# One slot of a fused decoder layer re-ordered: scores two pairs ahead behind attend, key groups ahead of it, the softmax half a pair later

### What does this kernel compute?

```python
x = layernorm(x + attn(x, key_params, value_params))          # gelu(x K^T), normalised, times V
q, k, v = x @ Wq, context @ Wk, context @ Wv                  # 16 heads of 64
x = layernorm(x + softmax(q k^T / 8) v @ Wo + bo)             # cross attention, the part of the change
e = argmax(x @ Wr + br); gate = softmax(x @ Wr + br)[e]
x = layernorm(x + gate * (gelu(x @ W1[e] + b1[e]) @ W2[e] + b2[e]))
```

### Which lines change?

The lists of a slot are re-ordered on PE, ACT, DVE and POOL; no operation is added or taken away. On PE the scores of pair p+2 stand directly behind `attend(p)`, where those of pair p+1 opened the slot; all key groups of an even pair stand ahead of `attend` and its value groups behind it; three groups stand between the transposes and `attend`, where there were two. On DVE the slot now ends with max and subtract of pair p+2 and starts with sum, reciprocal and normalise of pair p+1; the layer norm of this pair comes behind these. ACT's exponentials open the slot. POOL's copy of `x1t` runs a pair earlier. The last two value groups run inside slot 13, and the scores of pair 1 inside the opening.

```diff
-        even = [(1, KEYS, 4), (1, VALUES, 0), (1, KEYS, 5), (1, KEYS, 6), (1, KEYS, 7), (1, VALUES, 2),
-                (1, VALUES, 1), (1, VALUES, 3)]
-        odd = [g for i in range(4) for g in ((1, VALUES, 4 + i), (2, KEYS, i))]
+        even = [(1, KEYS, 4 + i) for i in range(4)] + [(1, VALUES, i) for i in (0, 2, 1, 3)]
+        odd = [(2, KEYS, 0), (1, VALUES, 4), (2, KEYS, 1), (1, VALUES, 6),
+               (1, VALUES, 5), (2, KEYS, 2), (1, VALUES, 7), (2, KEYS, 3)]
...
 # POOL, slot
-                x1t_copy(p + 2, s)
+                if not last:
+                    x1t_copy(p + 3, s + 1)
                 rstd(p)
...
 # PE, slot
-                cross_scores(p + 1, s + 1)
                 kz(0)
+                prob_transposes(p, s, last)
                 if not (isinstance(p, int) and p == 0):
                     ranks(p - 1)
-                prob_transposes(p, s, last)
                 if isinstance(p, int) and p == PADDED:
                     expert_counts(PADDED)
-                kz(1, 2)
+                if last and s == 1:
+                    kz(1)
+                else:
+                    kz(1, 2, 3)
                 attend(p, s)
-                kz(3)
-                kz(4, 5, 6)
+                cross_scores(p + 2, s + 2)
                 if last and s == 1:
-                    cross_scores(NT - 1, 3)
+                    kz(2, 3)
+                else:
+                    kz(4, 5)
                 x2_transpose(p, j)
-                kz(7)
+                kz(6, 7)
                 router_logits(p)
...
 # ACT, slot
+                exps(p + 1)
+                kz(0)
+                prob_copy(p)
                 if not (isinstance(p, int) and p == 0):
                     gate_exp(p - 1)
-                kz(0)
-                prob_copy(p)
-                exps(p + 1)
                 kz(1, 2, 3)
...
 # DVE, slot
-                maxes(p + 1)
                 if not first:
                     read_ranks(p - 1)
-                subtract_max(p + 1)
...
-                z_at(0)
+                sums(p + 1)
+                if s % 2 == 1:
+                    z_at(0)
+                reciprocals(p + 1)
+                normalise(p + 1)
                 if not first:
                     finish_row(p - 1, (s - 1) % 2)
-                sums(p + 1)
-                add_x1(p)
-                reciprocals(p + 1)
-                stats2(p)
                 if s % 2 == 1:
-                    z_at(1)
-                norm2(p, s)
-                normalise(p + 1)
-                if s % 2 == 0:
                     z_at(1)
                 if s % 2 == 0 and not last:
                     split_ctx(n + 2, (s // 2) % 2)
-                if last and s == 1:
-                    maxes(NT - 1)
-                    subtract_max(NT - 1)
+                add_x1(p)
+                stats2(p)
+                norm2(p, s)
+                maxes(p + 2)
+                if s % 2 == 0:
+                    z_at(0)
+                subtract_max(p + 2)
+                if s % 2 == 0:
+                    z_at(1)
                 choose(p)
```

More of the change, by code:

```diff
@@ L495, in _ @@
             pl.wait_ge(x1t_all_ok, NB)
+            x1t_copy(2, 0)
             for s in range(4):
@@ L500, in _ @@
                     slot(4 * i + s, s)
-            slot(NT - 4, 0, last=True)
+            slot(NT - 4, 0)
             slot(NT - 3, 1, last=True)
@@ L742, in kz @@
                     for place, g in places(s, last):
-                        if place in at and not (last and s == 1 and place >= 2):
+                        if place in at:
                             slot_group(p, s, n, place, g, last)
-                cross_scores(p + 1, s + 1)
                 kz(0)
+                prob_transposes(p, s, last)
                 if not (isinstance(p, int) and p == 0):
                     ranks(p - 1)
-                prob_transposes(p, s, last)
                 if isinstance(p, int) and p == PADDED:
                     expert_counts(PADDED)
-                kz(1, 2)
+                if last and s == 1:
+                    kz(1)
+                else:
+                    kz(1, 2, 3)
                 attend(p, s)
-                kz(3)
-                kz(4, 5, 6)
+                cross_scores(p + 2, s + 2)
                 if last and s == 1:
-                    cross_scores(NT - 1, 3)
+                    kz(2, 3)
+                else:
+                    kz(4, 5)
                 x2_transpose(p, j)
-                kz(7)
+                kz(6, 7)
                 router_logits(p)
@@ L769, in _ @@
             for n in range(9, OPEN):
+                if n == 15:
+                    cross_scores(1, 1)
                 if n == 12:
@@ L783, in _ @@
             ranks(NT - 3)
-            for place, g in places(1, True)[2:]:
-                slot_group(NT - 3, 1, NT // 2 - 2, place, g, last=True)
             pe.wait_ge(sub_ok, NT)
@@ L955, in _ @@
             slot(NT - 3, 1, NT // 2 - 2, last=True)
-            prob_copy(NT - 2)
             exps(NT - 1)
             gate_exp(NT - 3)
-            for place, g in places(1, True)[2:]:
-                kz_copy(OPEN + 8 * (NT - 3) + place, kz_of(place), (NT // 2 - 1) % 2, g)
+            prob_copy(NT - 2)
             prob_copy(NT - 1)
@@ L1244, in _ @@
             opening_part(6)
+            maxes(1)
+            subtract_max(1)
             opening_part(7)
@@ L1253, in _ @@
             sums(NT - 1)
+            reciprocals(NT - 1)
             read_ranks(NT - 3)
-            reciprocals(NT - 1)
             normalise(NT - 1)
```

### What does the profiler show before the change?

The page is one execution under the profiler, slowest core; times in us unless marked ns, Lnnn a source line. Parts: engine busy times, 40 slices in busy tenths (PEclk is TensorE's granted clock), DMA queues, the critical chain, the costliest instruction groups (busy, mean ns, idle before and its releaser), DMA issues.

```text
span 296.9 us, 6951 instructions
## 1 busy us (share of the span) xinstructions
PE 273.0 (92%) x2144; PEld 217.3 (73%) x2144; DVE 224.2 (76%) x747; ACT 206.3 (69%) x513; POOL 90.3 (30%) x148
## 2 busy tenths in 40 slices
PE   7996999999999999999999999999797689999950
PEld 2796998778778777777768777777555359999940
DVE  2456896897988888888888888888895627888860
ACT  2894539688978978978978978978645236666630
POOL 4014454001112202202202202202203203898884
PEclk9999999999999999999999999999999599999995
DMA  3999210000000000000000000000270021212110
GB/s 105 374 407 403 54 29 0 2 0 2 13 12 10 26 0 11 23 2 9 26 0 9 6 3 9 9 1 11 74 227 12 19 53 31 75 51 66 48 33 7
DMA packets 12877, 16.74 MB, mean 56 GB/s; under 512 B 1693, under 2 KB 10527, under 8 KB 12592
## 3 DMA queue, kind: packets, MB, share of 16 engines
q1 hardware_dynamic: 11456, 13.98, 14.0%
q0 software_dynamic: 1248, 2.14, 2.3%
q10 hardware_dynamic: 144, 0.26, 0.3%
HBM read 11.61 MB, written 5.22 MB: 57 GB/s over the span
## 4 chain that ended last, share of the span: by engine, by line
PE 62%; POOL 13%; DVE 8%; issue 7%; DMA 4%; ACT 3%; POOLq 1%; SPq 0%; DVEq 0%; ACTq 0%
PE b L678 9%; PE b L713 9%; PE b L624 6%; POOL out L513 6%; PE b L632 5%; PE b L625 5%; PE b L626 5%; PE b L634 5%; PE b L633 5%; POOL kp_all L522 5%; PE b L690 4%; PE b L595 1%; PE b L574 1%; DMA keyt_in<-in_keyt 1%; PE b L811 1%
## 5 line engine op out<-in xcount | busy, mean ns | idle before, releaser
L332 ACT ACTIVATE z_all<-b 64x256 f32<-64x256 f32 x184 | 69.4, 377 | 6.7 <-PE b L634 3.4
L474 POOL DMA_INDIRECT routed_rows<-row,posi x16 | 16.8, 1048 | 119.1 <-DVE posi L1189 118.8
L897 ACT ACTIVATE kp_all<-b 128x512 f32<-128x512 f32 x64 | 37.6, 595 | 17.6 <-PE b L626 15.9
L624 PE MATMUL b<-ctxt_hi,a_hi 96*128 96x256 f32 x128 | 39.6, 310 | 0.4 <-DVE split L1089 0.4
L625 PE MATMUL b<-ctxt_lo,a_hi 96*128 96x256 f32 x128 | 36.0, 282 | 0.0
L626 PE MATMUL b<-ctxt_hi,a_lo 96*128 96x256 f32 x128 | 35.9, 281 | 0.0
L978 ACT ACTIVATE kp_all<-b,kp_all 128x128 f32<-128x128 f32 x92 | 26.3, 369 | 13.1 <-PE b L811 13.1
L332 DVE COPY z_all<-b 64x256 f32<-64x256 f32 x72 | 29.8, 413 | 5.2 <-PE b L634 4.3
L678 PE MATMUL b<-kp_all,x1t 128*64 128x512 f32 x128 | 31.0, 605 | 1.8 <-POOL x1t L460 1.5
L713 PE MATMUL b<-z_all,pt_sb 128*64 128x128 f32 x512 | 31.5, 276 | 0.4 <-ACT pt_sb L918 0.3
L713 PEld LDWEIGHTS b<-z_all,pt_sb 128*64 128x64 f32 x512 | 27.7, 137 | 4.7 <-issue 2.2
(11 more groups left out here) (140 smaller groups left out, 570.6 us busy)
## 6 DMA issues: line engine op xcount, KB each, us to landing
ew_all<-in_experts SPq DMA_DIRECT2D x1, 2576.0 KB, 15.8
routed_rows<-pad_row SPq DMA_DIRECT2D x8, 264.0 KB, 3.1
w_all<-in_w SPq DMA_DIRECT2D x1, 2048.0 KB, 20.7
kp_all<-routed_rows SPq DMA_DIRECT2D x23, 66.0 KB, 1.8
x_in<-in_x SPq DMA_DIRECT2D x2, 512.0 KB, 5.7
x1t_all<-in_xt SPq DMA_DIRECT2D x3, 256.0 KB, 4.1
ctxt<-in_ctxt SPq DMA_DIRECT2D x8, 96.0 KB, 2.4
z_all<-in_wqt SPq DMA_DIRECT2D x1, 512.0 KB, 6.9
```

The costliest lines, as they stand in the source:

```text
L332: return copy(z_all[L * h2:L * (h2 + 1), q, pair, b, 2 * four:2 * four + 2, :], src, *how)
L624: mm(half, ah, ctxt_hi[:, q, :], start=True, stop=False)
L897: m = a(kp_all[:, q, 2 * g[2]:2 * g[2] + 2, :], bank.rearrange("p (c t) -> p c t", t=256), ACT.Copy)
```

### What were the times without the change?

| what | value |
|---|---|
| time, median of 3 runs (lowest, highest) | 299.95 us (298.77, 300.22) |
| the profiled execution: its own time, its span | 298.66 us, 296.9 us |
| PE busy | 273.0 us (92%) |
| VectorE (DVE) busy | 224.2 us (76%) |
| ScalarE (ACT) busy | 206.3 us (69%) |
| GpSimd (POOL) busy | 90.3 us (30%) |
| PE busy in the stretch from 100 to 131 us (in the loop) | 31.00 us of 31 |
| DVE, ACT busy in the same stretch | 25.50, 25.99 us of 31 |
| PE busy in the stretch from 224 to 240 us (end of cross attention, table) | 11.97 us of 16 |

### What was expected?

PE, busy 31.00 of 31 us in the loop, was taken as the bound, with DVE almost as tight. The terms summed as 299.95 - 1.4 - 0.8 + 0.8 = 298.5 us, with 8 chances in 10 between 295.0 and 302.8 us.

### Did it help?

Slower: a run takes 8.7% more time than it did.

The changed kernel takes 326.66 us (median of 4 runs, 325.51 to 330.71), the kernel before 300.09 us beside it (298.77 to 300.28). The ratio is 1.087, with a 95% interval from 1.081 to 1.093: by the medians it is 26.6 us slower. The profiled execution of the changed kernel is its longest one (330.71 us, span 329.0, mean granted clock 0.931; the three others have a median of 325.81 us at 0.942 to 0.947, and the ratio is taken from them), so stretches read from it come out a few us longer, and hold more time at the low clock, than a typical run.

What follows compares the result with a forecast made beforehand.

Steps and rivals of the forecast that it cites:

- PE has no gap in the loop, and no matmul is added or taken away, so only waits can move it.: Pair loop on PE: busy 31.00 us of 31, matmuls unchanged, so only waits hidden in the 11.02 us slot, or new ones, count.
- DVE's wait for the scores goes, worth 0.1 us a slot on PE.: Loop: DVE's 0.93 us wait before its max and PE's small router waits go, 0.1 us a slot.
- the 1.4 us in the sum: Loop: the gain from removed score and router waits, 0.1 us a slot over 14 slots.
- The norm, max, subtract and two z copies now stand ahead of the choice: 0.06 us a slot, a root's wait in every slot included.: DVE's slot: root waits and work between norm and expert's choice cost 0.06 us a slot, 0.8 us in all.
- Each slot, odd ones too, has the norm's wait for the root, 0.95 us.: DVE's slot: the 0.95 us wait for GpSimd's reciprocal root, before in 7 slots (6.0 us), comes in every slot.
- The end gains 0.8 us, since the copy of x1t stands a pair earlier.: End: PE's 1.5 us wait for the x1t copy goes; 0.8 counted, as the last pair's softmax still follows.
- The strongest way to the other side: DVE becomes the limit; PE waits 0.3 us every slot for the choice, 4 us less 0.8: 303.2 us; slower by over 0.5%: 0.26.

### Why was the prediction wrong?

298.5 us were forecast and 326.66 measured. The main cause is the softmax's new place in VectorE's list (with ScalarE's exponentials): with that order alone put back, the changed kernel took 312.8 us, 13.9 of the 26.6 us less, with the clock at 1.00 and PE's busy time in the first 13 slots at 144.0 us instead of 155.2. The chain behind it: the norm waits for GpSimd's root, then max, z copy, subtract and z copy of later work run ahead of the choice of the expert, and PE, which needs the choice for the ranks early in the next slot, stands still. An estimate of what the 13.9 us are made of: about 5 for the longer chain (0.4 us a slot at clock 1.00, over 13 slots), about 5 for the clock (the 5.3 us that dummy products in PE's gaps gave back), and 2.4 for the opening, where the first `attend` starts at 69.4 us with the old order and at 71.75 with the new.

- *PE has no gap in the loop, and no matmul is added or taken away, so only waits can move it.* Right as far as it goes, but it left out that a matmul can take longer behind a wait. PE's busy time for the same products over 13 slots grew from 143.6 to 155.2 us, and the granted clock was near half in stretches behind gaps (0.55 over 7.37 us behind a border where PE was busy for 0.74 of 1.55 us). With dummy products in the gaps and DVE's list unchanged, the clock stayed at 1.00 in the loop, and the kernel took 321.3 us, 5.3 less.
- *DVE's wait for the scores goes, worth 0.1 us a slot on PE.* That wait is gone, but PE gained nothing from it, and could not have: before, PE stood idle for 0.25 us in all of the 13 slots. VectorE's 0.93 us were slack, and the 1.4 us in the sum had no gap on PE to come from.
- *The norm, max, subtract and two z copies now stand ahead of the choice: 0.06 us a slot, a root's wait in every slot included.* This is the step that failed. The place was the right one, and its price, which no row backs, was far too small. From the norm to the choice VectorE now takes 4.0 us where it took 2.7 in an even slot, and 2.4 where it took 1.35 in an odd one, over a us a slot: 1.2 + 0.8 + 1.2 + 0.8 us of max, copy, subtract and copy now lie there in an even slot. At clock 1.00 two slots take 24.4 us for 22.2, 1.1 us a slot; 0.4 of it goes when the softmax order alone is put back, the rest belongs to the other lists, and the clock behind the gaps comes on top. VectorE's operations are the same; what changed is which of them stand between the norm and the choice. With both z copies moved ahead of the max, the time was 327.5 us: PE's wait only went from the PSUM bank, which a z copy has to empty, to the choice.
- *Each slot, odd ones too, has the norm's wait for the root, 0.95 us.* All 13 slots have it, as forecast, but it became 1.36 us (17.7 us in 13 slots), up to 1.9, because the row's place is now finished just before the moments and GpSimd scatters (1.05 us) and copies (0.31 us) ahead of the root. With the root computed first the wait was 0.98 us and the time 319.9 us, 6.8 less, of which some 2.6 us are the shorter slots at clock 1.00 and most of the rest goes with the clock.
- *The order of key and value groups was not priced at all.* Alone, in the kernel before, it costs 5.1 us in the even slots' list and 5.9 us in both lists (305.1 and 305.9 us). That the copies of the four value groups, which now end the even slot in a row, are the reason was not shown; with the even slots' list PE waits 3.2 us in 6 slots for the choice, where it had no such wait. These costs are not simply added: with the old softmax order, one value group moved to the head of the odd slot took the kernel from 312.8 to 322.8 us.
- *The end gains 0.8 us, since the copy of x1t stands a pair earlier.* That wait is gone, but between the `attend`s of pairs 13 and 15 the time grew from 14.5 to 18.5 us. The last two value groups stand ahead of the row's transpose, and ScalarE copies them (3.12 us) ahead of the transposed row, for which PE waits 2.71 us. The clock fell there too: `attend` of pair 13 took 3.48 us instead of 1.97. The timeline shows it:

```profile
245.75 3.12 ACT L332 ACTIVATE z_all<-b 64x256 f32<-64x256 f32 x8 [4.81 <-PE b L636]
...
248.89 0.28 ACT L928 ACTIVATE x2t<-b 128x128 f32<-128x128 f32 x1
...
249.22 0.39 PE L725 MATMUL b<-small_in,x2t 128*128 128x8 f32 x2 [2.71 <-ACT x2t L928]
```

- *The opening was not priced.* The first `attend` starts 4.5 us later: max and subtract of pair 1 now stand ahead of the opening's last z copy on DVE, and PE waits 1.93 us for that copy's bank (key group at 69.98 us). With the softmax order put back it starts 2.1 us later than before.
- *The strongest way to the other side* named PE's wait for the choice and gave it 0.3 us a slot and 303.2 us. The place was right, though PE waits there not in every slot but at the border from an even to an odd one; the price lacked the longer root wait, the clock, the group order, the opening and the end.

What stays open: with the softmax order put back 12.4 us are left, of which the group order alone explains 5 to 6. The other 6 lie in the slots (about 3) and at the end (2.8), with little ahead of them; of the end, the late row copy above (the same 2.71 us in the kernel with the old softmax order) is read from the traces and was not tried by itself. PE's scores behind `attend`, its transposes ahead of the ranks and GpSimd's earlier copy were not put back one by one.

### What carries over to other kernels?

When one engine has no gap and two others are four fifths busy, a new order is priced by walking the chain of each result that the first engine waits for, operation by operation on the engine that makes it, with the waits in between; totals of busy time, and slack seen in the old order, said nothing about it here. Softmax work that is done early can take the place of work that is needed now: with it out of the way between the norm and the choice, 13.9 us came back. A gap on PE can cost twice, for itself and for the clock behind it, and the second part is not sure: the clock fell behind some gaps of a us and not behind others.

### What did the runs show of the hardware that was not expected?

The clock fell behind gaps of about a us, on a PE that was otherwise full. At one border PE was held for 0.79 us and, 0.66 us of work later, for 0.81 us, and then ran at a mean of 0.55 for 7.37 us:

```profile
131.28 0.66 PE L692 MATMUL b<-ident,pn_sb 128*128 128x128 f32 x4 [0.79 <-DVE z_all L332]
...
132.75 0.18 PE L732 MATMUL b<-oh_b,before_b 128*128 128x8 bf16 x1 [0.81 <-DVE oh_b L1175]
```

With the same kind of border filled with dummy products it stayed at 1.00. But not every such border did it: of the six with two gaps, four were followed by a low clock, and two, with gaps of 0.89 and 0.55 us (107 us) and of 0.78 and 0.61 us (213 us), by 1.00. The pair of gaps is not needed either: with a value group at the head of the odd slot and the old softmax order, a single gap of 1.09 us was followed by an `attend` of 3.61 us instead of 1.97, while one of 1.05 us in another slot was followed by one of 1.97. In the kernel with the old softmax order PE idled for 9.8 us over the 13 slots, spread over them (in its eight middle slots no wait of more than 0.6 us, in all slots one of 1.3), and the mean clock stayed at 1.00: the stretch was 10.0 us longer than before, as much as the idle time, where the changed kernel's 12.65 us of idle time went with 24.0. Which gaps lower the clock stays open; that filling them keeps it up is shown.
